# A two-layer vision tower on one core: the last square sum, the wall products by token halves, the residual out of PSUM, and the decay as a tanh

### What is the reference?

```python
h = h + L0_ffn(_layernorm(h))
x = _layernorm(h)                          # input of layer 1's scan
biv = (x @ Wb + bb).reshape(b, s, nb, 3)   # the turn's axis and angle
dec = jax.nn.sigmoid(x @ Wd + bd)          # one decay for each token
inj = x @ Wi + bi
def step(h, ins):                          # over the tokens
    bv, dc, ij = ins
    rot = _quat_rotate(h, bv)              # needs norm(bv), cos(norm/2), sin(norm/2)/norm
    return dc * rot + ij
y = (hs - mu) / jnp.sqrt(var + 1e-05) * gamma + beta
return y + x                               # and the layer: h + (y + x)
```

### What does the change do?

**Walls.** Each wall group is a product of its own for each token half. The lower half of groups 0 and 1 is started when three of the five tiles are turned; then PE waits for all tiles and makes the upper half of both, and after these groups 2 and 3. `wall_mm` now counts six steps (lower 0, lower 1, upper 0, upper 1, group 2, group 3), and the readers' counts follow. The banks of turned tiles 0 and 2 and of the last summed tile are changed so that the early products find a free bank.

**Residual.** ACT's `summed_out` writes h + layernorm(h) in one instruction, as the PSUM rows scaled by `rplus` = rstd + 1 with the norm's offset as bias, in place of the plain copy. POOL makes `rplus` for each tile from `rstd`, and ACT waits for it. POOL's adds of `xn` are gone, and its adds of `beta` follow each tile, one tile behind.

**Square sum.** DVE moves all three components out before the first cross product, and the last cross product stands behind the square sum. ACT squares after all three of its own.

**Decay.** sigmoid(z) is written as 0.5 tanh(z/2) + 0.5: ACT makes the tanh of both halves where the sigmoid stood, and one more instruction behind the sine scales and shifts it. POOL makes half of the bias and a column of 0.5 (`half_t`) early in the program.

```diff
-        OUT_BANKS = (4, 5, 6, 7, 0)
+        OUT_BANKS = (4, 5, 6, 7, 3)
-        TURN_BANKS = {0: (0, 1, 2, 3, 4), 2: (2, 3, 4, 5, 6), 3: (1, 2, 3, 4, 5), 4: (5, 6, 7, 0, 1)}
+        TURN_BANKS = {0: (0, 1, 2, 3, 4), 2: (2, 3, 4, 5, 6), 3: (0, 2, 1, 4, 5), 4: (5, 6, 7, 0, 1)}
...
             def summed_out(i):
                 r = ROWS[i]
-                act.activation(h[0:r, i, 0:DIM], ps[0:r, OUT_BANKS[i], 0:DIM], ACT.Copy).then_inc(ln[2]["xn"], 1)
+                act.wait_ge(plus_ready, i + 1)
+                act.activation(h[0:r, i, 0:DIM], ps[0:r, OUT_BANKS[i], 0:DIM], ACT.Identity, scale=rplus[0:r, i:i + 1],
+                               bias=xn_off[0:r, i:i + 1]).then_inc(ln[2]["xn"], 1)
...
             def wall_out(func, dst, n, half, bias=None, scale=1.0):
-                act.wait_ge(wall_mm, bank // 2 + 1)
+                act.wait_ge(wall_mm, 2 * half + n // 2 + 1)
...
             bvec_out(0)
             bvec_out(1)
-            square(0, 2)
-            square(1, 2)
             bvec_out(2)
-            square(2, 5)
+            square(0, 3)
+            square(1, 3)
+            square(2, 3)
             act.wait_ge(nsq_ready, 4)
             act.activation(h_norm[:], nsq[:], ACT.Sqrt, scale=0.25).then_inc(norm_ready, 1)
+            act.wait_ge(half_ready, 2)
             for hh in range(2):
-                wall_out(ACT.Sigmoid, dec[64 * hh:64 * hh + 64, :], 3, hh).then_inc(dec_ready, 1)
+                wall_out(ACT.Tanh, dec[64 * hh:64 * hh + 64, :], 3, hh, half_t[:, 0:1], 0.5).then_inc(dec_ready, 1)
             act.wait_ge(ang_ready, 1)
             act.activation(sin_h[:], half_ang[:], ACT.Sin).then_inc(sin_ready, 1)
+            act.wait_ge(dec_ready, 2)
+            act.activation(dec[:], dec[:], ACT.Identity, scale=0.5, bias=half_t[:, 1:2]).then_inc(dec_ready, 1)
             act.activation(habs[:], half_ang[:], ACT.Abs).then_inc(habs_ready, 1)
...
+            pool.wait_ge(pk2_in, 48)
+            pool.tensor_scalar(half_t[:, 0:1], p2("ball")[:, 3:4], 0.5, None, ALU.mult).then_inc(half_ready, 1)
+            pool.memset(half_t[:, 1:2], 0.5).then_inc(half_ready, 1)
...
+            for i, r in enumerate(ROWS):
+                pool.wait_ge(off_ready, i + 2)
+                pool.tensor_scalar(rplus[0:r, i:i + 1], rstd[0:r, i:i + 1], 1.0, None, ALU.add).then_inc(plus_ready, 1)
+                if i:
+                    pool.wait_ge(ln[2]["xn"], 2 * i)
+                    pool.tensor_tensor(h[0:ROWS[i - 1], i - 1, 0:DIM], h[0:ROWS[i - 1], i - 1, 0:DIM], p2("beta", ROWS[i - 1]),
+                                       ALU.add).then_inc(base2_ready, 1)
             pool.wait_ge(ln[2]["xn"], 2 * NTILES)
-            for i, r in enumerate(ROWS):
-                pool.tensor_tensor(h[0:r, i, 0:DIM], h[0:r, i, 0:DIM], xn[0:r, i, :], ALU.add).then_inc(hx_ready, 1)
-                pool.wait_ge(hx_ready, NTILES + 1 + i)
-                pool.tensor_tensor(h[0:r, i, 0:DIM], h[0:r, i, 0:DIM], p2("beta", r), ALU.add).then_inc(base2_ready, 1)
+            pool.tensor_tensor(h[0:ROWS[4], 4, 0:DIM], h[0:ROWS[4], 4, 0:DIM], p2("beta", ROWS[4]), ALU.add).then_inc(base2_ready, 1)
...
             bvec_out(0)
             bvec_out(1)
-            dve.wait_ge(bvec_ready, 2)
-            dve.wait_ge(nsq_ready, 2)
+            bvec_out(2)
+            dve.wait_ge(bvec_ready, 3)
+            dve.wait_ge(nsq_ready, 3)
             crossed(2, 0, 1, -1.0)
-            bvec_out(2)
-            dve.wait_ge(bvec_ready, 4)
+            dve.wait_ge(bvec_ready, 5)
             mark(dve.tensor_tensor(nsq[:], bsq[:, 2, :], bsq[:, 1, :], ALU.add))
-            dve.wait_ge(bvec_ready, 5)
-            dve.wait_ge(nsq_ready, 3)
             crossed(0, 1, 2, -1.0)
-            crossed(1, 0, 2, 1.0)
             dve.wait_ge(bvec_ready, 6)
             dve.wait_ge(dve_step, own[0])
             dve.scalar_tensor_tensor(nsq[:], nsq[:], 1e-16, bsq[:, 0, :], ALU.max, ALU.add).then_inc(nsq_ready, 1)
+            crossed(1, 0, 2, 1.0)
...
-            dve.wait_ge(dec_ready, 2)
+            dve.wait_ge(dec_ready, 3)
...
-            x_split(3)
-            for n in range(4):
-                dsts = [ps[0:128, 2 * n + hh, 0:HALF] if n < 3 else ps[0:64, 6 + hh, 0:HALF] for hh in range(2)]
-                by_halves(dsts, products(hi_a[:, w], hi_b[:, w], lo_a[:, w], lo_b[:, w])).then_inc(wall_mm, 1)
+            pe.wait_ge(tr[3]["act"], 3)
+            pe.wait_ge(tr[3]["dve"], 6)
+            wall(0, 0).then_inc(wall_mm, 1)
+            wall(1, 0).then_inc(wall_mm, 1)
+            x_split(3)
+            wall(0, 1).then_inc(wall_mm, 1)
+            wall(1, 1).then_inc(wall_mm, 1)
+            for n in (2, 3):
+                wall(n, 0)
+                wall(n, 1).then_inc(wall_mm, 1)
```

### What does the profiler show before the change?

How to read it: one execution, slowest core, us unless ns; L and a number is a source line. 1 busy time by engine, 2 the same in 40 slices (tenths; PEclk the granted TensorE clock), 3 DMA queues, 4 the chain that set the end, 5 groups by cost and what they waited for, 6 DMA issues and landing times.

```text
span 426.3 us, 7922 instructions
## 1 busy us (share of the span) xinstructions
PE 355.1 (83%) x2632; PEld 339.9 (80%) x2632; DVE 330.9 (78%) x759; ACT 243.6 (57%) x454; POOL 46.9 (11%) x68
## 2 busy tenths in 40 slices
PE   5799988797999999999999999860024599999991
PEld 5699765797999999999999999760022499999991
DVE  2887357749988888888888887688989867878842
ACT  1344266765576766766766766758104536767630
POOL 5157000014000000000000000060000024000004
PEclk9986579599899999999999999986555579999997
DMA  8902000019433333222222233120000043636301
GB/s 288 331 2 75 0 2 0 2 53 393 154 104 101 101 101 102 81 104 61 97 84 84 98 103 131 55 75 1 0 1 1 1 139 86 245 135 203 110 2 39
DMA packets 10700, 39.93 MB, mean 94 GB/s; under 512 B 1569, under 2 KB 2530, under 8 KB 10546
## 3 DMA queue, kind: packets, MB, share of 16 engines
q1 hardware_dynamic: 9154, 33.69, 23.7%
q0 software_dynamic: 1088, 5.48, 3.5%
q10 hardware_dynamic: 432, 0.43, 0.3%
HBM read 38.72 MB, written 0.87 MB: 93 GB/s over the span
## 4 chain that ended last, share of the span: by engine, by line
PE 73%; DVE 17%; ACT 4%; issue 3%; DMA 1%; POOL 1%; POOLq 0%; DVEq 0%
PE ps L1619 27%; PE ps L1579 15%; PE ps L1661 4%; PE ps L1789 3%; PE ps L1790 3%; PE ps L1786 3%; PE ps L1787 3%; PE ps L1784 3%; PE ps L1593 2%; PE ps L1972 2%; DVE hs L1371 2%; PE ps L1974 2%; PE ps L1977 2%; PE ps L1973 2%; PE ps L1976 2%
## 5 line engine op out<-in xcount | busy, mean ns | idle before, releaser
L1619 PE MATMUL ps<-xs,w_hi 128*128 128x272 f32 x384 | 66.1, 295 | 0.6 <-DVE w_lo L1185 0.6
L1619 PE MATMUL ps<-xs,w_lo 128*128 128x272 f32 x384 | 65.3, 292 | 0.0
L1619 PEld LDWEIGHTS ps<-xs,w_hi 128*128 128x128 f32 x384 | 56.1, 194 | 0.8 <-issue 0.8
L1619 PEld LDWEIGHTS ps<-xs,w_lo 128*128 128x128 f32 x384 | 55.7, 192 | 0.0
L570 ACT ACTIVATE gact<-ps,b1x 128x544 f32<-128x544 f32 x48 | 34.3, 715 | 29.0 <-PE ps L1619 29.0
L577 ACT ACTIVATE lin<-ps,b1x 128x544 f32<-128x544 f32 x48 | 34.3, 714 | 23.1 <-PE ps L1619 23.0
L1619 PE MATMUL ps<-xa_lo,w_hi 128*128 128x272 f32 x192 | 40.4, 292 | 0.0
L1169 DVE TENSOR_TENSOR lin<-gact,lin 128x544 f32<-128x544 f32 x48 | 35.2, 734 | 5.0
L585 ACT ACTIVATE hid_hi<-lin 128x544 fp32r<-128x544 f32 x48 | 31.2, 650 | 7.2 <-DVE lin L1169 7.2
L1176 DVE TENSOR_TENSOR hid_lo<-lin,hid_hi 128x544 fp32r<-128x544 f32 x48 | 34.9, 728 | 0.3 <-ACT hid_hi L585 0.3
L1506 DVE SCALAR_TENSOR_TENSOR hid_lo<-ps,hid_hi 128x272 fp32r<-128x272 f32 x54 | 23.6, 439 | 13.7 <-ACT hid_hi L785 11.7
(11 more groups left out here) (301 smaller groups left out, 866.2 us busy)
## 6 DMA issues: line engine op xcount, KB each, us to landing
raw<-in_w SPq DMA_DIRECT2D x25, 768.0 KB, 5.7
raw<-in_w SPq DMA_DIRECT2D x9, 576.0 KB, 3.8
raw<-in_w SPq DMA_DIRECT2D x16, 288.0 KB, 2.8
comb_bc<-comb_dram POOLq DMA_DIRECT2D x1, 3264.0 KB, 14.7
xp_sb<-in_xp SPq DMA_DIRECT2D x3, 357.0 KB, 6.0
pk_sb<-in_pk SPq DMA_DIRECT2D x1, 615.5 KB, 5.5
comb_bc<-comb_dram POOLq DMA_DIRECT2D x1, 544.0 KB, 7.4
hsrt<-rows_dram POOLq DMA_DIRECT2D x1, 388.0 KB, 3.6
```

The costliest lines, as they stand in the source:

```text
L1619: ins = pe.matmul(dsts[hh], w, x[:, hh * HALF:(hh + 1) * HALF], start=(n == 0), stop=(n == len(parts) - 1), skip_group_check=True)
```

### How long did it take before?

| what | value |
|---|---|
| median of 3 runs | 427.44 us (425.4 to 431.25) |
| profiled execution | 428.11 us, of which 426.3 us are its span |
| busy share of the span | PE 83%, DVE 78%, ACT 57%, POOL 11% |
| mean granted TensorE clock | 0.878 of full speed |

### Did it help?

Run time went down by 0.93%.

The changed kernel takes 424.86 us in the median of 20 runs (422.61 to 429.79). The kernel before, run beside it, has a median of 430.47 (425.4 to 432.53). The ratio is 0.9907 with a 95% interval of 0.9879 to 0.9936: 2.75 to 5.2 us less, 4.0 in the middle. (The ratio is the estimate that the interval belongs to; the plain quotient of the two medians would be 0.987.) The gain is clear of zero, but under the two per cent that counts as faster here, as the prediction expected. The profiled execution takes 424.75 us with a span of 422.9 (before 428.11 and 426.3) at a mean granted clock of 0.881 (before 0.878).

What follows compares the result with a forecast made beforehand. The prediction took a DVE chain between norm and scan, slowed by POOL, as the bound; 0.49 + 1.43 + 0.40 = 2.32 us off the 427.44 median gave 425.1, range 422.7 to 428.3.

Steps and rivals of the forecast that it cites:

- From the split to the first `bvec`: Weight split on DVE: two splits at 0.955 us each instead of 2.40 together, a gain of 0.49 us.
- From the first `bvec` to the end of the sum: DVE's components, crosses and square sum: 4.91 us becomes 3.5, a gain of 1.43 from the add and two crosses.
- From the sum to `turns`: DVE idles 0.50 us there waiting for the root; the moved cross of 0.44 fits in and costs nothing.
- the shared table: Decay on ACT: tanh and sine share one table, so a 1.28 us load goes and 0.40 reaches `sinc`.
- Rival A: Decay on ACT: the tanh needs its own load, so the gain is 1.92 us, time 425.5; chance 0.27.
- the wall part: PE's wall products by halves stay ahead of DVE: cost 0, with 0 to 0.3 us as bounds.
- Rival D: Wall products by halves don't get ahead; DVE's components start 1.1 us later, gain 1.2, time 426.2; chance 0.06.
- The five longer outputs: Norm stage, ACT's second output per tile takes 0.18 us more; costed at 0, up to 0.9 if uncovered.
- B: Norm stage gives some back through longer ACT outputs and the last `beta` add; gain 1.2 us, time 426.3; chance 0.10.
- C: Norm stage: POOL's `rplus` comes late and ACT waits each tile; slower, 429.9 us at 1.6 per tile; chance 0.05.
- The scaling of `dec`: Behind the sine on ACT: costs about 0.52 us but is covered before DVE reads it; up to 0.5 if not.
- `half_t`: POOL near 40 us: two instructions of at most 0.2 us where POOL then idles until 92 us; cost 0.

Runs made afterwards that it cites:

- one-table kernel: The changed kernel with a one-element SiLU ahead of the tanh, so that another table is loaded there; ratio 0.9947 (0.9896 to 0.9997), split to `sinc` 9.82 us.
- the padded kernel: The changed kernel with five extra DVE instructions on unused data just ahead of the scan; 428.01 us, ratio 0.9991 (0.9947 to 1.0034).
- the two with fillers: The changed kernel with 15 unread PE products between scan and sort, alone and with the SiLU-loaded table; ratios 0.9959 and 0.9939.
- the kernel with the fillers alone: The changed kernel with 15 extra unread PE products in gaps between scan and sort, no other edit; ratio 0.9959 (0.9912 to 1.0005).
- the repeat: The changed kernel measured once more, unaltered, against the kernel before; 424.29 us, ratio 0.9879 (0.982 to 0.9938).
- The two-part kernel: The kernel before with the residual part and the walls by halves, without the new square-sum order and tanh; ratio 1.0005 (0.9958 to 1.0052).

### Why the prediction came out as it did

The time itself was met, 424.86 for 425.1, but the gain was not: I forecast 2.32 us or a ratio of 0.9946, which lies just outside the interval. That the time fits is in part luck: it was counted from 427.44, the median of three runs; from 430.47, the median of the twenty, the same gain would have given 428.2. Two questions, then: the chain, and what the time shows beyond it.

**The chain, term by term.** From the split to the first `bvec`: forecast 0.49, measured 2.82 - 2.25 = 0.57, since of two splits in a row the second starts 0.08 before the first ends (1.83 for two). From the first `bvec` to the end of the sum: forecast 1.43, measured 4.91 - 3.35 = 1.56; the pieces came as named (add 0.30, a cross 0.36, a cross hidden), and the rest is mostly that the add and the second cross start 0.09 and 0.07 before the step ahead of them ends, where before only one step did (0.08). From the sum to `turns`: 0.50 in both, so the moved cross was hidden. Table: forecast 0.40, measured nothing (from `turns` to `sinc` 4.11 and 4.12). Together 2.12.

**The step that failed** is the shared table: "I take the shared end, because the nearest rows show several functions on one table". That sine, absolute value and cosine share one says nothing of tanh. Rival A had it right: `sinc` is released by the sine. The price was right, though: with a table that does hold both, the one-table kernel got the 0.40, with the reciprocal late next. The list in the Trainium skill (ScalarE: Activation LUTs, Table sets: the hidden batching unit) names no set that holds the sine beside tanh, and the trace agrees: a load of 1.28 us at 287.52 for the tanh and another at 289.82 for the sine. That one table serves both when a SiLU loads it is what the one-table run adds.

**The term that was mis-sized** is the wall part, "I take 0, with 0 to 0.3 as the bounds". I asked only whether the walls by halves would be late, and never what the old walls would cost once DVE came earlier. The old walls held DVE for 0.55 us with POOL's adds gone (the residual part alone) and for 2.03 with the new square sum as well and the clock rising late (the change without the walls). The sum was not hurt, since the change has both parts; but its pieces are not each a gain. In the stretch the four parts alone give 1.13, -0.01, 0.00 and -0.16, together 0.96, and the whole gives 2.12 (the last two of the four in executions with a late clock). POOL's adds covered PE's lateness, and PE's lateness covers in its turn what POOL's absence frees: 0.55 of 1.65 with the residual part alone, and 2.05 of the 2.12 in the change without the walls. Rival D's mechanism is real, but its size belongs to the old walls: in the changed kernel PE started 1.36 us earlier and was ahead in both executions, in which the clock rose 2.96 and 2.95 us behind the first split. In three others with the same walls, the padded kernel and the two with fillers, it had fallen before the first wall product, and the first component came 0.14, 0.10 and 0.10 late: inside the bounds, but not 0.

**The costs put at nothing.** The five longer outputs and the wait for `rplus` were covered (8.74 us in both), so rivals B and C fall; `rplus` took 0.22, and 0.32 from the end of the offset to its own end, where I estimated 0.3 to 0.35 with a handover on either side. The scaling of `dec` ended at 291.96, DVE read it at 292.12: covered, by 0.16. `half_t` was mis-sized without effect: its first instruction took 1.12 us, not 0.2, from 40.16 on, where DVE's split of `p_hl` (7.16 us) was still running; the split ended at 41.20 and `half_t` at 41.28, and POOL was idle behind it.

**What the time shows beyond the chain.** The profiled spans differ by 3.4: 2.12 in the stretch, 0.11 ahead of it, and 1.18 behind the scan's start (122.76 before, 121.58 after; the sort alone 6.56 and 5.97), where the prediction let the rest move up unchanged. That last part goes with PE's clock, not with other work: behind the scan's start the programs are the same but for the last experiments' fillers, and the twelve experiments take 121.0 to 121.9 there, except the change without the residual, with 122.7. In the sort the clock rose 42.4 us behind the scan's start before and 41.1 after, 43.0 in the change without the residual, and 39.8 in the kernel with the fillers alone, which takes 121.1.

Single executions of one kernel lie up to 7 us apart, and the first statistics of the norm stage fall anywhere from 271.16 to 276.63 us in these profiles, so that most of the spread arises ahead of the change. It goes with the granted clock: in the later comparisons the executions of the kernel before with a mean of 0.880 or 0.881 take 425.2 to 426.4 us, those with 0.870 or 0.871 take 430.2 to 431.7. A median depends on how many of either were drawn, and the first comparison drew few of the short ones: 2 of 20 executions of the kernel before took less than 426.5, in the later three 9 of 31, 12 of 29 and 11 of 35, with medians of 427.8, 427.9 and 427.8 in place of 430.47. Against these the changed kernel's 424.86 is 2.9 to 3.1 us less, so a good part of what lies between 2.2 and 4.0 is the draw. The lowest runs of the first comparison are 425.4 and 422.61, a difference of 2.8, closer to the chain's 2.2 than the 4.0 of the ratio.

The five comparisons of kernels that hold the whole change without padding gave 0.9879 to 0.9959, that is 1.8 to 5.2 us of about 428, and two of the three with the smallest gain have the shorter chain of the one table. I take the chain's 2.2 as shown, and what is left above it as open: chance in where the clock rises, or an effect of the shift on that, could both give it. The pad speaks for the second: 2.36 us more ahead of the scan cost 3.7 in the median against the repeat, which has only six runs. The two-part kernel speaks for caution: it has 1.64 of the chain's gain and a ratio of 1.0005. No experiment tried the same work at a fixed clock.

### What carries over to other kernels?

A part that gains nothing alone can be what another part's gain depends on: when a step of a chain gets shorter, look again at every producer that was just early enough, at the slower clock that the rows show, and cost the old order of its work there too. A slow neighbour on POOL shows in DVE's rows as steps above their price elsewhere, and that difference is a gain that can be counted before the change is made. Whether two functions share a table was decided here by a load that is or isn't there; without such a row it is a coin to be bounded, not a term of the sum.

### What did the runs show of the hardware?

- POOL's adds and some DVE steps slow each other where they run side by side: two splits 1.83 or 2.40 us, the add 0.43 or 0.73 to 0.77, POOL's add 0.59 or 1.24. A one-column POOL instruction that takes 0.21 elsewhere took 1.12 beside a long DVE split and ended 0.08 behind it. Not every step is hit: in the kernel before, two `bvec` out of PSUM take 1.03 beside two POOL adds of 0.60 (284.28 to 285.56), as they do without POOL.
- One table serves SiLU, tanh, sine and the absolute value (one load of 1.28 us, the change with a SiLU ahead of the tanh); the tanh by itself loads one that does not serve the sine (loads at 287.52 and 289.82).
- The granted clock stayed at 1.2 GHz through a stretch with PE busy for 1.75 of 2.00 us (338 to 340 in the kernel with fillers). The sort's thirty products, the same in all these kernels, took 5.4 to 6.8 us, with the clock rising in their course.
- The same program differs by some 7 us of 425 from one execution to the next (422.61 to 429.79 in the changed kernel), and the granted clock goes with it: 0.884 and 0.870 in these two.
